# Perceiver layers with a data-dependent block loop: the code behind the block count laid down twice, and forty unread products

### What is the reference?

```python
allowed = (j <= seg_ids[:, :, None]) & (j > seg_ids[:, :, None] - LOOKBACK)     # j: context row, LOOKBACK = 128
for l in range(4):
    q, k, v = jnp.split(rmsnorm(x, n1[l]) @ Wqkv[l].T + bqkv[l], 3, axis=-1)    # 16 heads of 16
    x = x + merge_heads(sdpa(rope(q), rope(k), v, causal_bias)) @ Wo[l].T + bo[l]
    qc = rmsnorm(x, n2[l]) @ Wq_c[l].T
    kc, vc = jnp.split(memory @ Wkv_c[l].T, 2, axis=-1)
    x = x + merge_heads(sdpa(qc, kc, vc, cross_bias)) @ Wo_c[l].T
    h3 = rmsnorm(x, n3[l])
    x = x + (silu(h3 @ Wg[l].T) * (h3 @ Wu[l].T)) @ Wd[l].T
x = x0 + rmsnorm(x, nf)
x = x + window_attention(layernorm(x))      # 16 tokens back, sigmoid
x = x + quantised_mlp(layernorm(x))         # bitlinear(silu(gate) * up)
```

### What does the change do?

On TensorE, ScalarE, VectorE and GpSimd everything behind the load of the count is put into `rest(further)`. It is laid down twice, under one branch: `rest(False)` has no `all_blocks` at all, `rest(True)` has all eight, as loops of `nb` passes without an `If` of their own. SyncE's program is as before. Near its end TensorE also gets 28 and 12 products of 256 bf16 columns into banks whose contents nothing reads.

```diff
@@ TensorE
             def all_blocks(l, b):
...
-                with pe.If(nb > 0):
-                    with pe.Fori(0, nb) as j:
+                with pe.Fori(0, nb) as j:
...
+            def unread_products(use, n):
+
+                next_bank(NL, use)
+                pe.wait_ge(*free_for(NL, use))
+                for i in range(n):
+                    mm = pe.matmul(bank(NL, use)[:, 0:WROUNDS * P], identB[:, :], bandB[:, :, :].rearrange("p r n -> p (r n)"),
+                                   start=True, stop=True)
+                    if i == 0:
+                        mm.then_inc(full(NL, use), 1)
+                mm.then_inc(free(NL, use), 1)
...
             nb = pe.value_load(NB[0:1, 0:1], min_val=0, max_val=NBLK)
-            outputs_T(0, 7)
-            all_blocks(0, 0)
-            scores(0, 9)
...
+
+            def rest(further):
+                outputs_T(0, 7)
+                if further:
+                    all_blocks(0, 0)
+                scores(0, 9)
...
+                out_proj(NL, 1, "mwo1", Wt[:, 3, :, :], "pw1")
+                unread_products("idle0", 28)
+                hidden_T(0)
+                quantised_gate_up(1, 1)
+                unread_products("idle1", 12)
+                rounded_T(1)
+                quantised_gate_up(2, 0)
...
+            uses_so_far, quad_so_far = dict(uses), list(quad_use)
+            with pe.If(nb < 1):
+                rest(False)
+            with pe.Else():
+                uses.clear()
+                uses.update(uses_so_far)
+                quad_use[:] = quad_so_far
+                rest(True)
@@ ScalarE, and VectorE and GpSimd in the same way
+            with act.If(nb < 1):
+                rest(False)
+            with act.Else():
+                rest(True)
```

More of the change, by code:

```diff
@@ L548, in all_blocks @@
                 read = quad_reads(range(4))
-                with pe.If(nb > 0):
-                    with pe.Fori(0, nb) as j:
[L553 to L590, removed]
-                            if i >= 2:
[L592 to L601, removed]
@@ L759, in sums, with layer @@
                   .then_inc(full(NL, "sum"), 1)
-            def layer(l):
+            def layer(l, further):
                 rotated_T(l, 1, 1, 1)
@@ L828, in layer @@
                 outputs_T(l, 9)
-                all_blocks(l, 1)
+                if further:
+                    all_blocks(l, 1)
                 gate_up(l, 0, 5)
@@ L971, in _ @@
[L971 to L1002, removed]
@@ L1021, in _ @@
[L1021 to L1037, removed]
@@ new lines, in all_blocks @@
+                with act.Fori(0, nb) as j:
+                    c = act.snap((l * B + b) * nb + j)
+                    act.wait_ge(g_kt_full, c + 1)
+                    nc.scalar.activation(QKT[b][:, :, L:L + P], psD[1][:, :].rearrange("p (s n) -> p s n", s=4), ACT.Copy,
+                                         scale=SCALE).then_inc(g_kt_set, 1)
+                    for i, (q, r) in enumerate(GRP):
+                        act.wait_ge(g_max, c * NGRP + i + 1)
+                        if i >= 3:
+                            act.wait_ge(g_t_full, c * NGRP + i - 2)
+                        for s in range(4):
+                            h = q * H + SG_H * s + r
+                            a = nc.scalar.activation(Pr[:, i % 3, s * P:(s + 1) * P], quad[i % 2][:, s * P:(s + 1) * P],
+                                                     ACT.Exp, bias=nmN[:, h:h + 1], accum_out=lB[:, h:h + 1])
+                        a.then_inc(g_exp, 1)
+                    act.wait_ge(g_dm, c + 1)
+                    nc.scalar.activation(al[:, :], dm[:, :], ACT.Exp).then_inc(g_al, 1)
+                    act.wait_ge(g_out, c + 1)
@@ L1390, in layer @@
                 query_strips(l, 1, 1)
-                all_blocks(l, 0)
+                if further:
+                    all_blocks(l, 0)
                 copy_oT(l, 0, "coT0")
@@ L1548, in _ @@
-            squares(1, 0, 1)
-            self_strips(1, 0, 1, 1)
-            exp(1, 0)
-            query_max_strips(1, 1)
-            strip_outputs(1, 0)
-            exp(1, 1)
-            query_max_strips(1, 2)
-            exp(1, 2)
-            self_strips(1, 1, 0, 0)
-            for l in range(1, NL - 1):
-                layer(l)
-            sum_abs(0)
-            sum_abs(1)
-            sum_abs(2)
-            self_strips(NL - 1, 1, 0, 1)
-            strip_outputs(NL - 1, 1)
-            self_strips(NL - 1, 1, 1, 0)
@@ L1677, in _, with rest @@
-            quantised_gates(3, 1)
-            scale_hidden(2)
-            scale_hidden(3)
+            def rest(further):
+                if further:
+                    all_blocks(0, 0)
+                copy_oT(0, 0, "coT0")
+                query_max_strips(0, 8)
+                split_high(0, 2)
+                squares(0, 2, 0)
+                exp(0, 8)
+                query_max_strips(0, 9)
+                exp(0, 9)
+                strip_outputs(0, 8)
+                split_high(0, 3)
+                silu_table()
+                split_high(0, 4)
+                gate(0, 0, 0)
+                gate(0, 0, 1)
+                gate(0, 0, 2)
+                strip_outputs(0, 9)
+                split_high(0, 5)
+                gate(0, 0, 3)
+                split_high(0, 6)
+                gate(0, 0, 4)
+                split_high(0, 7)
+                if further:
+                    all_blocks(0, 1)
+                split_high(0, 8)
+                copy_oT(0, 1, "coT1")
+                gate(0, 0, 5)
+                split_high(0, 9)
+                gate(0, 0, 6)
+                squares(0, 2, 1)
+                gate(0, 0, 7)
+                split_high(0, 10)
+                squares(1, 0, 0)
+                split_high(0, 11)
+                split_high(0, 12)
+                gate(0, 1, 0)
+                split_high(0, 13)
+                gate(0, 1, 1)
+                split_high(0, 14)
+                gate(0, 1, 2)
+                gate(0, 1, 3)
+                split_high(0, 15)
+                gate(0, 1, 4)
+                gate(0, 1, 5)
+                gate(0, 1, 6)
+                self_strips(1, 0, 0, 1)
+                self_strips(1, 0, 0, 0)
+                gate(0, 1, 7)
+                exp_table()
+                self_strips(1, 0, 1, 0)
+                query_max_strips(1, 0)
+                squares(1, 0, 1)
+                self_strips(1, 0, 1, 1)
+                exp(1, 0)
+                query_max_strips(1, 1)
+                strip_outputs(1, 0)
+                exp(1, 1)
+                query_max_strips(1, 2)
+                exp(1, 2)
+                self_strips(1, 1, 0, 0)
+                for l in range(1, NL - 1):
+                    layer(l, further)
+                sum_abs(0)
+                sum_abs(1)
+                sum_abs(2)
+                self_strips(NL - 1, 1, 0, 1)
+                strip_outputs(NL - 1, 1)
+                self_strips(NL - 1, 1, 1, 0)
+                strip_outputs(NL - 1, 2)
+                self_strips(NL - 1, 1, 1, 1)
+                query_max_strips(NL - 1, 3)
+                copy_oT(NL - 1, 0, "oT0")
+                split_high(NL - 1, 0)
+                exp(NL - 1, 3)
+                sum_abs(3)
+                squares(NL - 1, 1, 0)
+                query_max_strips(NL - 1, 4)
+                strip_outputs(NL - 1, 3)
+                split_high(NL - 1, 1)
+                key_strips(NL - 1, 0)
+                query_max_strips(NL - 1, 5)
+                exp(NL - 1, 4)
+                sum_abs(4)
+                exp(NL - 1, 5)
+                sum_abs(5)
+                query_strips(NL - 1, 0, 0)
+                strip_outputs(NL - 1, 4)
+                strip_outputs(NL - 1, 5)
+                query_strips(NL - 1, 0, 1)
+                copy_oT(NL - 1, 1, "oT1")
+                query_max_strips(NL - 1, 6)
+                squares(NL - 1, 1, 1)
+                exp(NL - 1, 6)
+                sum_abs(6)
+                query_max_strips(NL - 1, 7)
+                exp(NL - 1, 7)
+                sum_abs(7)
+                key_strips(NL - 1, 1)
+                strip_outputs(NL - 1, 6)
+                query_strips(NL - 1, 1, 0)
+                strip_outputs(NL - 1, 7)
+                query_strips(NL - 1, 1, 1)
+                if further:
+                    all_blocks(NL - 1, 0)
+                copy_oT(NL - 1, 0, "coT0")
+                query_max_strips(NL - 1, 8)
+                split_high(NL - 1, 2)
+                squares(NL - 1, 2, 0)
+                exp(NL - 1, 8)
+                sum_abs(8)
+                query_max_strips(NL - 1, 9)
+                exp(NL - 1, 9)
+                sum_abs(9)
+                sum_abs(10)
+                sum_abs(11)
+                act.wait_ge(asum_set, 3 * ABS_CHUNKS)
+                strip_outputs(NL - 1, 8)
+                split_high(NL - 1, 3)
+                silu_table()
+                split_high(NL - 1, 4)
+                gate(NL - 1, 0, 0)
```

(408 more changed lines are left out.)

900 lines of the change are left out of this document (300 added, 600 removed).

### What did one profiled run look like?

One profiled execution on the slowest core, in us unless ns is written; L12 is line 12 of the kernel. 1 busy time (PEld: TensorE's weight loads), 2 busy tenths in 40 slices (PEclk: granted clock), 3 DMA queues, 4 the chain that ended last, 5 costly groups with the idle time before them and its releaser, 6 DMA issues.

```text
span 640.0 us, 13698 instructions
## 1 busy us (share of the span) xinstructions
PE 575.3 (90%) x5804; PEld 429.8 (67%) x5806; DVE 353.6 (55%) x680; ACT 279.9 (44%) x490; POOL 117.7 (18%) x124
## 2 busy tenths in 40 slices
PE   4988987999999889999998989999898979999856
PEld 1566655798776556888776657987665547997624
DVE  5895443457554444476544445575554443663687
ACT  0255343634255325523444436342553536445523
POOL 4242100012233100011413000122312000343010
PEclk9999997999999998999999999999999978999978
DMA  8700010020500200100501100104000100000000
GB/s 336 319 2 34 2 68 3 3 67 2 197 4 2 99 4 1 31 39 1 198 2 35 68 4 3 67 1 193 7 2 6 63 3 3 2 1 2 2 1 33
DMA packets 4691, 30.49 MB, mean 48 GB/s; under 512 B 1153, under 2 KB 1665, under 8 KB 2818
## 3 DMA queue, kind: packets, MB, share of 16 engines
q1 hardware_dynamic: 4610, 29.35, 12.2%
HBM read 28.82 MB, written 0.52 MB: 46 GB/s over the span
## 4 chain that ended last, share of the span: by engine, by line
PE 76%; DVE 10%; ACT 7%; issue 4%; DMA 1%; POOL 1%; POOLq 0%; SPq 0%; DVEq 0%
PE psD L326 17%; PE QD L622 12%; PE psD L635 9%; PE QD L408 7%; PE QD L443 4%; ACT PTR L1237 3%; PE QD L436 3%; PE QD L394 3%; PE psD L320 3%; DVE AQ L1774 2%; PE QD L431 2%; PE psD L463 2%; PE psD L359 2%; PE psD L484 2%; PE psD L470 2%
## 5 line engine op out<-in xcount | busy, mean ns | idle before, releaser
L1237 ACT ACTIVATE PTR<-QD 128x2048 f32<-128x2048 f32 x40 | 75.1, 1878 | 43.7 <-PE QD L436 22.1
L2447 POOL TENSOR_TENSOR rstd<-ms,mhalf 128x2 f32<-128x2 f32 x26 | 19.9, 764 | 292.5 <-DVE ms L1700 291.2
L326 PE MATMUL psD<-WAB,hT 128*128 128x256 f32 (+1 forms) x216 | 69.7, 464 | 2.2 <-DVE hT L1715 2.2
L622 PE MATMUL QD<-HH,WFH 128*128 128x256 f32 x224 | 67.5, 301 | 3.3 <-DVE WFL L1875 3.3
L1774 DVE TENSOR_REDUCE AQ<-QD 128x8 f32<-128x2048 f32 (+1 forms) x24 | 55.0, 2291 | 27.0 <-PE QD L408 27.0
L1875 DVE TENSOR_TENSOR WFL<-WC,WFH 128x512 fp32r<-128x512 f32 x64 | 48.0, 755 | 33.8 <-ACT WFH L1282 33.7
L1771 DVE TENSOR_REDUCE AQ<-QD 128x16 f32<-128x2048 f32 x16 | 36.7, 2293 | 53.2 <-PE QD L408 53.2
L622 PE MATMUL QD<-HL,WFH 128*128 128x256 f32 x224 | 63.4, 283 | 0.0
L622 PE MATMUL QD<-HH,WFL 128*128 128x256 f32 x224 | 63.4, 283 | 0.0
L635 PE MATMUL psD<-WC,HID 128*128 128x256 f32 x256 | 58.2, 381 | 0.0
L326 PEld LDWEIGHTS psD<-WAB,hT 128*128 128x128 f32 x216 | 39.7, 195 | 20.9 <-issue 14.1
(11 more groups left out here) (172 smaller groups left out, 1036.0 us busy)
## 6 DMA issues: line engine op xcount, KB each, us to landing
WC<-in_wc SPq DMA_DIRECT2D x4, 3072.0 KB, 11.3
WAB<-in_wa SPq DMA_DIRECT2D x4, 1024.0 KB, 5.0
WAB<-in_wb SPq DMA_DIRECT2D x4, 1024.0 KB, 4.9
WF<-in_wf SPq DMA_DIRECT2D x1, 3072.0 KB, 22.4
bias<-in_bias SPq DMA_DIRECT2D x4, 512.0 KB, 3.8
WAB<-in_wt SPq DMA_DIRECT2D x1, 1024.0 KB, 4.9
X<-in_x SPq DMA_DIRECT2D x2, 256.0 KB, 2.8
out_x<-X SPq DMA_DIRECT2D x4, 128.0 KB, 1.7
```

What stands on the lines that cost most here:

```text
L326: mm = pe.matmul(bank(l, use)[:, col:col + n], lhs(k), rhs(k), start=(k == 0), stop=(k == KT - 1))
L622: mm = pe.matmul(S[:, w * L:(w + 1) * L], wp[:, m, :], hp[:, k, :], start=(k == 0 and j == 0), stop=(k == KT - 1 and j == 2))
L1237: nc.scalar.activation(PTR[:, r % 2, :], QD[:, :], ACT.Exp, scale=SCALE).then_inc(t_exp, 1)
```

### What were the times without the change?

| what | value |
|---|---|
| median of 3 runs | 640.14 us (639.63 to 642.19) |
| profiled execution: its own time, its span | 642.88 us, 640.0 us |
| PE busy | 575.3 us (90%), 5804 matmuls |
| DVE / ACT / POOL busy | 353.6 (55%) / 279.9 (44%) / 117.7 us (18%) |
| chain that ended last | PE 76%, DVE 10%, ACT 7%, issue 4% |
| granted TensorE clock, mean | 0.971 |

### What was predicted before the run?

TensorE, busy for 90% of the span, was taken to set the time. Sum: 640.1 - 12.0 - 2.0 - 1.0 + 0.6 = 625.7 us, range 620.0 to 632.5.

### Did it help?

The edit saved 2.9% of the run time.

| | before | changed | ratio (95% interval) |
|---|---|---|---|
| median | 640.26 us | 622.54 us (620.17 to 622.98) | 0.9711 (0.9678 to 0.9743) |
| profiled execution: time, span | 642.88, 640.0 us | 622.84, 621.1 us | |
| granted TensorE clock, mean | 0.971 | 0.989 | |

A forecast was written before the change was run, and what follows sets the result against it.

The forecast's parts named there:

- The stretch of 56 matmuls behind each layer's first skip goes to the third layer's 7.32 us, 12.0 us less: TensorE, from one transpose to the next mask product: three layers reach the third's pace, 4.05 + 3.50 + 4.48 = 12.0 us less.
- half of that last microsecond in each layer: Behind the first skips: removing the third layer's 1.02 us from all four would give 4.1 us; half taken, 2.0 us.
- The 28 and 12 unread products gain 1 us: TensorE near the end: they fill the wait for HID, before quantised products at half clock; 1 us gained.
- The doubt that they might not hold the clock: 28 products, estimated 3 us, fill half the 5.87 us hole, perhaps not enough; the twelve then take 2.6 us, not 1.3.
- The jump over the second copy costs 0.6 us: At each engine's end, for VectorE right behind the last result, one long jump: 0.6 us lost.
- The way to the other side, that the straight program meets the late loads elsewhere,: Late loads only shift, same half clock, products and jump add 2 to 3 us: 642.5 us; slower by over 0.5% 0.03.

### Why was the prediction right, and where a step was off?

The prediction was 625.7 us in a range from 620.0 to 632.5; measured 622.54 us.

**The main cause is TensorE's own branch over a long body that is never run.** With those eight skips taken out of TensorE's program alone, and nothing else changed, the kernel took 619.51 us against 638.02; with the same done on the three other engines it took 637.92. With the eight branches kept but a one-product body under them it took 620.16 us. TensorE lands on code that has not been loaded yet, and waits 2.1 to 3.5 us for it where no queue of products covers the time: at each of the six skips where it stood still, a packet of 16 KB on its instruction queue started inside the gap or up to 1.7 us ahead of it, and TensorE resumed 1.3 to 1.7 us after the packet's end. Where the skips were taken out or the body was short, no such packet came there. The Trainium skill's "Runtime: NRT & Kernel Launch", section "Instruction fetch mechanics", says that a taken branch to a target outside the current window of two pages forces a fetch before execution goes on, and that fetch blocks are 16 KiB; the runs agree, with 58 against 47 packets of about 16 KB and the packets at the gaps. The Trainium skill's "Advanced Engine Details and Errata", section "Control Flow Timing", gives about 51 ns for an unconditional branch and about 108 ns for compare-and-branch; the runs agree that the branch itself is small, since the stretch with a short skip took 6.02 us, as without one.

**"The stretch of 56 matmuls behind each layer's first skip goes to the third layer's 7.32 us, 12.0 us less": right in kind, too small.** The third layer had a gap of its own, hidden down to 1.02 us by queued products. All four stretches went to 6.02 us, 17.2 us less. The prediction took half of that last microsecond in each layer, 2.0 us in all; 1.30 us came off below the 7.32 us in every one. Together 14.0 us were forecast for these places and 17.2 measured. About 9.5 us of this are the gaps (2.96 + 2.10 + 1.02 + 3.46), the rest is mostly half clock behind them. The clock's part scatters: in the run with only TensorE's skips left, two gaps of 2.10 and 3.01 us were followed by full clock, and the stretches took 8.29 and 8.90 us. The prediction took its rows from an execution in which all three long gaps were followed by half clock, 2.6 us above the median.

**The term that was missing: the second skips of the first two layers, 1.73 and 1.64 us.** The profile named VectorE's `WFL`, a tile of weights, as what ended those gaps of 1.48 and 1.40 us, and the prediction counted nothing for them. They went when TensorE's skips alone went, and stayed (1.28 and 1.45 us) when VectorE's went. They were instruction loads too.

**"The 28 and 12 unread products gain 1 us": open.** The doubt that they might not hold the clock was right: 28 of them took 3.22 us and left a hole of 2.81 us, and the next four products ran at half clock (1.91 us). In the profiled run of the changed kernel the quantised part was 1.65 us longer than before, with the last products at half clock. With one copy of the code, 619.02 us with them stood against 621.16 us without, on the same chip, which is the forecast sign at twice its size; with two copies the kernel without them had the lower median (620.93 against 622.54 us) but the higher ratio to its own runs of before (0.9737 against 0.9711).

**"The jump over the second copy costs 0.6 us": borne out by the traces, not by the times.** No row stood behind this term. From the start of the last output to the end of the span it was 2.6 us with one copy, 3.1 and 3.9 us with two; the medians without unread products, 621.16 us with one copy and 620.93 with two, do not show it.

**The total is closer than its terms, and that is luck.** By the traces, the places of the first skips gave 3.2 us more than forecast and the second skips 3.4 us that were not forecast; the unread products stood at 1.65 us lost in place of 1.0 gained, and the profiled execution of the kernel before, from which the terms were read, lay 2.7 us above the 640.1 us from which they were subtracted. These misses partly cancelled, and 3.2 us were left.

**The way to the other side, that the straight program meets the late loads elsewhere,** did not come true. TensorE has one stall of 1.6 us in the last layer, ahead of the causal mask products, that is in every kernel, branch or none, before (459.00) and after (444.23); the profile calls it "issue". It is no late load: the last packet of TensorE's instruction queue had ended 9.6 us before TensorE went on in the kernel before, and 3.7 us in the changed one. By its program TensorE waits there for ScalarE's copies of the transposed queries and keys, and it went on 0.06 to 0.07 us after that copy's end in all eight kernels. In the kernel before:

```profile
458.32 0.58 ACT L1213 ACTIVATE AQ<-psD 128x512 f32<-128x512 f32 x1
...
458.97 0.56 PEld L398 LDWEIGHTS QD<-causB,identB 128*128 128x128 bf16 x4 [1.97 <-issue]
```

ScalarE was busy with three sums over weights from 456.20 to 458.42 us (L1307), just ahead of that copy.

### What carries over to other kernels?

On the engine that sets the pace and has no queued work to cover the landing, a body that is skipped costs nothing by its test and branch and much by its length: there, put the common case in one straight run of code and the rare one behind it, or make the skipped body small. On the three other engines the skips can stay: here they cost nothing that could be measured, though why is not shown beyond their being less busy (18% to 55% against TensorE's 90%). Where a gap follows a skip, doubt the releaser that the profile names for it, and doubt "issue" as well: the time of the packets on the engine's instruction queue tells a late load from a wait for data. Take a stretch of equal work from each layer as the yardstick; the smallest of them is still no floor.

### What did the runs show that was not expected?

- The same skip cost 5.35, 4.80, 1.30 and 5.78 us in the four layers. Where products were still queued behind the landing, a gap of 1.02 us was all that showed.
- A gap of 2 to 3 us drops the clock in one execution and not in the next: the fourth stretch took 11.80 us at 0.71 with a gap of 3.46 us, and 8.90 us at 1.00 with a gap of 3.01; the second had a gap of 2.10 us both times, and took 10.82 us at 0.68 and 8.29 us at 1.00.
- The same word, "issue", stood for two things: behind the skips for a load of instructions, and ahead of the last layer's causal mask for 1.6 us of waiting for ScalarE, which was busy with sums that only this layer has.
